# Query's and value's last 64 channels as one stage per image, in place of two narrow column-tiled stages

**Profiler page.** One profiled execution on the slowest core, in us unless ns is written; L12 is line 12 of the kernel. 1 busy time (PEld: TensorE's weight loads), 2 busy tenths in 40 slices (PEclk: granted clock), 3 DMA queues, 4 the chain that ended last, 5 costly groups with the idle time before them and its releaser, 6 DMA issues.

```text
span 1127.3 us, 19101 instructions
## 1 busy us (share of the span) xinstructions
PE 1034.4 (92%) x5643; PEld 702.2 (62%) x5694; DVE 978.2 (87%) x2859; ACT 879.5 (78%) x2167; POOL 789.7 (70%) x919
## 2 busy tenths in 40 slices
PE   5886999999999999999999999999999999887965
PEld 4664776666757576766667575767676676453622
DVE  0679767999989898999999898989999999788686
ACT  3546758797989888897979798888979886866545
POOL 4346375878788787878787887878787887665334
PEclk9988899999999999999999999999999999999979
DMA  8111000101001010101010010101010000000000
GB/s 347 51 44 43 1 27 27 50 5 48 24 19 53 10 62 10 61 10 58 5 65 6 20 51 10 62 10 61 10 62 1 24 9 17 12 21 13 16 13 23
DMA packets 23686, 41.14 MB, mean 36 GB/s; under 512 B 3648, under 2 KB 20384, under 8 KB 21280
## 3 DMA queue, kind: packets, MB, share of 16 engines
q1 hardware_dynamic: 23584, 39.93, 10.4%
HBM read 31.02 MB, written 7.99 MB: 35 GB/s over the span
## 4 chain that ended last, share of the span: by engine, by line
DVE 37%; PE 23%; ACT 21%; issue 8%; POOL 8%; DMA 2%; SPq 0%; DVEq 0%; POOLq 0%; ACTq 0%
DVE bank L2278 8%; PE bank L575 6%; ACT xh L1312 3%; PE bank L607 3%; ACT y_sb L1321 3%; ACT early L1298 3%; DVE y_f L2561 2%; DVE ya L2541 2%; DVE st_a L2336 2%; DVE bank L2268 2%; PE bank L609 2%; PE bank L618 2%; PE bank L617 2%; ACT prod L1298 2%; ACT sq_f L1375 2%
## 5 line engine op out<-in xcount | busy, mean ns | idle before, releaser
L2278 DVE SCALAR_TENSOR_TENSOR bank<-padA,c_col,bank 128x406 f32<-128x406 f32 x560 | 358.4, 640 | 8.8
L575 PE MATMUL bank<-x_sb,w_emb 128*128 128x392 f32 x576 | 218.6, 508 | 4.6 <-ACT padB L1239 1.8
L1298 ACT ACTIVATE prod<-padB,c_col 128x196 f32<-128x196 f32 x432 | 176.1, 452 | 20.2 <-DVE padB L2290 15.0
L575 PEld LDWEIGHTS bank<-x_sb,w_emb 128*128 128x128 f32 x576 | 100.9, 192 | 61.5 <-issue 10.1
L1298 ACT ACTIVATE early<-padB,c_col 128x196 f32<-128x196 f32 x288 | 118.4, 448 | 5.2 <-POOL accB L3578 5.1
L3544 POOL TENSOR_TENSOR yg<-y_f,c_gout 128x512 f32<-128x512 f32 (+2 forms) x73 | 92.8, 1272 | 38.8 <-DVE y_f L2561 38.8
L553 PE MATMUL bank<-accA,w_sq 128*128 128x196 f32 x256 | 67.7, 346 | 14.3 <-POOL accB L3578 11.2
L3560 POOL TENSOR_TENSOR prod<-prod 128x392 f32<-128x392 f32 x48 | 49.0, 1022 | 41.3 <-ACT prod L1298 41.3
L2541 DVE SCALAR_TENSOR_TENSOR ya<-th,bank 128x512 f32<-128x512 f32 (+2 forms) x73 | 49.7, 680 | 25.7 <-ACT th L1370 25.6
L724 PE MATMUL bank<-w_in,xq 128*128 128x512 bf16 (+2 forms) x252 | 66.5, 380 | 5.7 <-ACT xq L1364 3.1
L3563 POOL TENSOR_TENSOR prod<-prod 128x392 f32<-128x392 f32 x48 | 48.8, 1016 | 32.3 <-ACT prod L1298 32.3
(11 more groups left out here) (320 smaller groups left out, 2985.3 us busy)
## 6 DMA issues: line engine op xcount, KB each, us to landing
x_sb<-xt SPq DMA_DIRECT2D x16, 1176.0 KB, 5.3
out<-o_sb SPq DMA_DIRECT2D x64, 96.0 KB, 1.9
w_sq<-squares SPq DMA_DIRECT2D x1, 3840.0 KB, 15.8
h_sb<-txt SPq DMA_DIRECT2D x32, 51.8 KB
out<-o_sb SPq DMA_DIRECT2D x32, 48.0 KB, 2.0
h_sb<-txt SPq DMA_DIRECT2D x32, 44.2 KB
w_in<-win SPq DMA_DIRECT2D x1, 1024.0 KB, 17.8
h<-h SPq DMA_DIRECT2D x16, 48.0 KB, 1.9
```

Source lines behind the costliest of these rows:

```text
L575: done = mm(pE[:, 0:2 * N_PATCH], w_emb[:, k, m, :], x_sb[:, k, :], start=k == 0, stop=k == KC - 1)
L1298: made = go(grid(prod[ACC[s] ^ 1][:, k, :]), tap_view(padB[min(s, 2)], SIDE, k), ACT.Copy, scale=tapcol(s, 1, k))
L2278: v.scalar_tensor_tensor(grid(acc if k == TAPS - 1 else run), tap_view(pad, ROWS_A, k), tapcol(s, 0, k), grid(run), ALU.mult, ALU.add).the ...
```

**Old kernel.**

- time before: 1126.78 us, median of 3 (1126.5 to 1127.37)
- profiled execution: 1129.06 us, its span 1127.3 us, mean granted clock 0.979
- TensorE busy: 1034.4 us (92%)
- VectorE busy: 978.2 us (87%)
- ScalarE busy: 879.5 us (78%)
- GpSimd busy: 789.7 us (70%)

**Task.**

```python
def _mlp(x, w1, b1, w2, b2):
    h = jax.nn.gelu(x @ w1 + b1, approximate=False)
    return h @ w2 + b2
q = _mlp(x, qw1, qb1, qw2, qb2)      # x: tokens after layernorm, D = 192
k = _mlp(x, kw1, kb1, kw2, kb2)
v = _mlp(x, vw1, vb1, vw2, vb2)
scores = jnp.einsum('bid,bjd->bij', q, k) / SCALE
scores = scores * mask               # band of 64
y = jnp.einsum('bij,bjd->bid', scores, v)
```

**Change tried.** The narrow stages of query and value are gone. A stage rest_query_value makes, for each image, a tile with the query's last 64 channels in one half of the partitions and the value's in the other: one full matmul and one row tile per image. The first image's tile has the query above and the value below (kept in hq), the second's the other way round (kept in hv), so scores and values read other halves. The weights are put together once, in the set-up, by small copies into free blocks of the query's weights, and the biases into two new columns. Units are renumbered, and the key's first layer, which keeps its narrow stage, now comes ahead of the query's. ScalarE has the same number of evictions, renamed and reordered alike. The drain's and the first turns' lists change in the same way; they are left out here.

```diff
@@ -57,7 +57,7 @@
 AA, B0A, B1A, AB0, AB1, BB = range(6)
 
 
-U_XT, U_Q1, U_K1, U_V1, U_K2, U_V2, U_SC, U_Y = 0, 3, 6, 9, 12, 15, 18, 20
+U_XT, U_K1, U_Q1, U_V1, U_QV, U_K2, U_V2, U_SC, U_Y = 0, 3, 6, 8, 10, 12, 15, 18, 20
 UNITS = 23
 ACT_UNITS = 18
 EMB_BB, EMB_GA, EMB_LA = range(3)
@@ -199,7 +199,7 @@
         hq, hk, hv = sb("hq", [P, 3, T]), sb("hk", [P, 3, T]), sb("hv", [P, 3, T])
         k2 = sb("k2", [P, 3, T])
         v_sb = sb("v_sb", [P, TILES, 2, D])
-        c_qk = sb("c_qk", [P, 9])
+        c_qk = sb("c_qk", [P, 11])
         r_key = sb("r_key", [P, TILES, 2])
         sc0 = sb("sc0", [P, 2, 2 * P])
         sc1 = sb("sc1", [P, 2, P + ROWS[2]])
@@ -372,6 +372,9 @@
             return h_sum, (pair * H_LAYERS + layer - F1_) * B_SUMS
 
         HALF = (slice(0, DB), slice(DB, P))
+
+
+        pair_rest = (hq, hv)
         ACC = {G_: 1, L_: 1, F1_: 0, F2_: 0, F3_: 0}
 
         EARLY = [(t_haar, haar), (w_glob, w1w), (c_col[:], cols),
@@ -600,13 +603,23 @@
                 dst = [unit_bank(a, u0 + c)[:, 0:T] for c in range(2)]
                 for c in range(2):
                     unit_free(a, u0 + c)
-                    if u0 == U_Q1 and c == 0:
+                    if u0 == U_K1 and c == 0:
                         took(a, U_XT + 2)
-                    if u0 == U_K2 and c == 0 and first(a):
-                        pe.wait_ge(s_qkw, QK_STEPS)
                     mm(dst[c], w[:, AA, :], src[:, c, :], start=True, stop=False)
                 for c in range(2):
                     mm(dst[c], w[HALF[c], B0A + c, :], src[HALF[c], 2, :], start=False, stop=True).then_inc(at_full, 1)
+
+            def rest_query_value(a):
+
+                w = w_sq[:, SQUARES.index("qw1")]
+                dst = [unit_bank(a, U_QV + c)[:, 0:T] for c in range(2)]
+                for c in range(2):
+                    unit_free(a, U_QV + c)
+                    if c == 0 and first(a):
+                        pe.wait_ge(s_qkw, QK_STEPS)
+                    mm(dst[c], w[:, AB0 + c, :], xT[:, c, :], start=True, stop=False)
+                for c in range(2):
+                    mm(dst[c], w[HALF[c], BB, :], xT[HALF[c], 2, :], start=False, stop=True).then_inc(at_full, 1)
 
             def mlp_half(a, name, u0, src):
 
@@ -634,10 +647,10 @@
                     for img in range(2):
                         dst = unit_bank(a, U_V2 + 2)[0:n, img * D:(img + 1) * D]
                         mm(dst, hv[:, img, tok_cols(2)], w_v2[:, 0, :], start=True, stop=False)
-                        done = mm(dst, hv[:, 2, tok_cols(2)], w_v2[:, 1 + img, :], start=False, stop=True)
+                        done = mm(dst, pair_rest[img][:, 2, tok_cols(2)], w_v2[:, 2 - img, :], start=False, stop=True)
                     done.then_inc(at_full, 1)
                     return
-                took(a, U_V1 + 2)
+                took(a, U_QV + 1)
                 unit_free(a, U_V2)
                 unit_free(a, U_V2 + 1)
                 for t in range(2):
@@ -646,8 +659,8 @@
                            start=t == 0, stop=False, skip_group_check=True)
                 for t in range(2):
                     for img in range(2):
-                        done = mm(unit_bank(a, U_V2 + img)[:, t * D:(t + 1) * D], hv[HALF[img], 2, tok_cols(t)],
-                                  w_v2[HALF[img], 1 + img, :], start=False, stop=True, skip_group_check=True)
+                        done = mm(unit_bank(a, U_V2 + img)[:, t * D:(t + 1) * D], pair_rest[img][HALF[1 - img], 2, tok_cols(t)],
+                                  w_v2[HALF[1 - img], 2 - img, :], start=False, stop=True, skip_group_check=True)
                         if t == 1:
                             done.then_inc(at_full, 1)
 
@@ -668,7 +681,7 @@
                 for t, at, n in SCORE_PARTS:
                     for img in range(2):
                         done = mm(unit_bank(a, U_SC + img)[0:ROWS[t], at:at + n], k2[HALF[img], 2, tok_cols(t)],
-                                  hq[HALF[img], 2, t * P:t * P + n], start=False, stop=True, skip_group_check=True)
+                                  pair_rest[img][HALF[img], 2, t * P:t * P + n], start=False, stop=True, skip_group_check=True)
                         if t == 2:
                             done.then_inc(at_full, 1)
 
...
@@ -908,21 +925,19 @@
                 if on[3]:
                     layer_F2(it - 3)
                 if on[4]:
-                    mlp_wide(it - 4, 'qw1', U_Q1, xT)
+                    mlp_wide(it - 4, 'kw1', U_K1, xT)
                 if on[6]:
                     rounded_token_transposes(it - 6, 4)
                 if on[1]:
                     embed_chunk(it - 1, EMB_GA, range(0, 2))
                 if on[4]:
-                    mlp_half(it - 4, 'qw1', U_Q1, xT)
+                    mlp_half(it - 4, 'kw1', U_K1, xT)
                 if on[6]:
                     ffn_in(it - 6, 4)
                 if on[4]:
-                    mlp_wide(it - 4, 'kw1', U_K1, xT)
+                    mlp_wide(it - 4, 'qw1', U_Q1, xT)
                 if on[1]:
                     embed_chunk(it - 1, EMB_GA, range(2, 4))
-                if on[4]:
-                    mlp_half(it - 4, 'kw1', U_K1, xT)
                 if on[2]:
                     layer_L(it - 2)
                 if on[4]:
@@ -932,7 +947,7 @@
                 if on[1]:
                     embed_chunk(it - 1, EMB_GA, range(4, 6))
                 if on[4]:
-                    mlp_half(it - 4, 'vw1', U_V1, xT)
+                    rest_query_value(it - 4)
                 if on[6]:
                     ffn_out(it - 6, 3)
                 if on[4]:
...
@@ -1254,6 +1265,11 @@
                 go(dst[:, c, :], unit_bank(a, u0 + c)[:, 0:T], func,
                    bias=colA(name) if c < 2 else colB(name)).then_inc(at_act, 1)
 
+            def rest_out(a, c):
+                took(a, U_QV + c)
+                go(pair_rest[c][:, 2, :], unit_bank(a, U_QV + c)[:, 0:T], ACT.Gelu,
+                   bias=c_qk[:, 9 + c:10 + c]).then_inc(at_act, 1)
+
             def keys_out(a, c):
                 took(a, U_K2 + c)
                 go(k2[:, c, :], unit_bank(a, U_K2 + c)[:, 0:T], ACT.Identity,
@@ -1513,7 +1529,7 @@
                 if on[1]:
                     products(it - 1, G_, range(0, 1))
                 if on[4]:
-                    mlp_out(it - 4, U_Q1, hq, 'qb1', ACT.Gelu, 0)
+                    mlp_out(it - 4, U_K1, hk, 'kb1', ACT.Gelu, 0)
                 if on[1]:
                     products(it - 1, G_, range(1, 2))
                     products(it - 1, G_, range(2, 3))
@@ -1523,13 +1539,13 @@
                 if on[1]:
                     products(it - 1, G_, range(4, 5))
                 if on[4]:
-                    mlp_out(it - 4, U_Q1, hq, 'qb1', ACT.Gelu, 1)
+                    mlp_out(it - 4, U_K1, hk, 'kb1', ACT.Gelu, 1)
                 if on[1]:
                     products(it - 1, G_, range(5, 6))
                 if on[3]:
                     products(it - 3, F3_, range(0, 1))
                 if on[4]:
-                    mlp_out(it - 4, U_Q1, hq, 'qb1', ACT.Gelu, 2)
+                    mlp_out(it - 4, U_K1, hk, 'kb1', ACT.Gelu, 2)
                 if on[3]:
                     products(it - 3, F3_, range(1, 2))
                     products(it - 3, F3_, range(2, 3))
@@ -1540,7 +1556,7 @@
                 if on[6]:
                     round_hidden(it - 6, 3)
                 if on[4]:
-                    mlp_out(it - 4, U_K1, hk, 'kb1', ACT.Gelu, 0)
+                    mlp_out(it - 4, U_Q1, hq, 'qb1', ACT.Gelu, 0)
                 if on[6]:
                     if it - 6 in LEFT:
                         round_tokens(it - 6, par, 5)
@@ -1557,19 +1573,19 @@
                 if on[1]:
                     products(it - 1, G_, range(8, 9))
                 if on[4]:
-                    mlp_out(it - 4, U_K1, hk, 'kb1', ACT.Gelu, 1)
-                    mlp_out(it - 4, U_K1, hk, 'kb1', ACT.Gelu, 2)
+                    mlp_out(it - 4, U_Q1, hq, 'qb1', ACT.Gelu, 1)
+                    mlp_out(it - 4, U_V1, hv, 'vb1', ACT.Gelu, 0)
                 if on[2]:
                     loc_out(it - 2)
                 if on[6]:
                     mean_square(it - 6, 4, par)
                 if on[4]:
-                    mlp_out(it - 4, U_V1, hv, 'vb1', ACT.Gelu, 0)
+                    mlp_out(it - 4, U_V1, hv, 'vb1', ACT.Gelu, 1)
                 if on[6]:
                     rounded_hidden(it - 6, 3)
                 if on[4]:
-                    mlp_out(it - 4, U_V1, hv, 'vb1', ACT.Gelu, 1)
-                    mlp_out(it - 4, U_V1, hv, 'vb1', ACT.Gelu, 2)
+                    rest_out(it - 4, 0)
+                    rest_out(it - 4, 1)
                 if on[2]:
                     products(it - 2, F1_, range(0, 1))
                 if on[6]:
...
@@ -2618,7 +2634,16 @@
                 v.tensor_copy(c_qk[top, 0:1], pT[1][top, 1:2])
                 v.tensor_copy(c_qk[low, 1:2], pT[1][low, 1:2])
```

(121 more changed lines are left out.)

**Forecast.** The prediction took TensorE to bound the thirteen full turns: 9.6 us saved, less 3 for PSUM bank waits, plus 0.4 from the drain, gives 7 us, so 1119.8 us, with 1115.5 to 1125 in 8 cases of 10.

**Effect.** New time over old: 1.0070, so slower.

The changed kernel takes 1133.6 us (median of four runs, 1133.13 to 1138.32) where the kernel before takes 1126.69 (with a fourth run beside the three of the table above). The ratio is 1.0070, with a 95% interval of 1.0043 to 1.0097: slower by about 6.9 us. In a second comparison, on another occasion, it took 1134.85 against 1128.86, ratio 1.0056 (1.0042 to 1.0070). So it is 6 to 7 us slower, where 7 us faster was forecast.

A forecast was written before the change was run, and what follows sets the result against it.

The forecast's parts named there:

- The price of the stages: In each full turn two narrow stages removed (2.68 us), one wide-built stage added (1.94 us): 0.74 us saved, 9.6 over thirteen.
- TensorE bounds the turn: In the thirteen full turns TensorE, busy 58.55 of 60 us, sets the pace; VectorE leaves 3.6 us.
- The failed term: Full turns: value's wide stage and key's second product wait for PSUM banks, 0.2 to 0.3 us a turn, about 3 us.
- The failed step: In the drain's three pairs TensorE is padded with dummy products, so the removal gains little: 0 to 1 us.
- The way to the other side: Full turns: late ScalarE evictions make TensorE wait over 0.9 us, net loss 0.16 a turn, 1129 us; slower given 0.08.

**Why the prediction was wrong.**

The forecast was 7 us faster, the result 6.9 us slower. The main cause: the narrow stages of query and value were not only work, they were the work that TensorE did while ScalarE emptied PSUM's two banks and while, in the last three pairs of images (the drain), the feed-forward's results came from ScalarE and VectorE. Taking them out exposed those waits, and in the full turns they ate the whole gain (1.14 us of waits against 0.93 a turn), and the drain lost some 6 us. With one ScalarE eviction moved up in the turns and the old stages put back for the last three pairs, the kernel took 1124.62 us where the kernel before takes 1128.86 and the change 1134.85 on the same chip. That is 10.2 us between the change and its repaired form, with the new stage in all thirteen turns of both.

- **The price of the stages held.** The forecast had TensorE save 0.74 us a turn. The new stage, put at 1.94 us, takes 1.93 us once its bank wait is removed. The removal itself was worth a little more, 0.93 us, as the two embedding stages beside it became 0.1 us shorter each.
- **TensorE bounds the turn.** True at 61.9 us: the 0.54 us of wait that one moved eviction removed shortened the turn by 0.53. But only to 61.41 us. With the next wait of TensorE removed as well, by an embedding product moved behind the new stage, the turn stayed there, ScalarE's wait for GpSimd's sums had grown from 0.3 to 2.2 us a turn, and TensorE waited longer for VectorE (8.3 us in ten turns in place of 5.9). So of the 0.74 forecast (9.6 us in all) no more than 0.41 under the old 61.82, 4.9 us over twelve turns, was shown to be within reach.
- **The failed term: 0.2 to 0.3 us a turn for the two PSUM banks.** It was 1.14 us. The two places that the estimate named, value's wide stage and the key's second layer, came to 0.60, and 0.54 lay in the new stage, which it had not named. The forecast asked only when the banks that value's and the key's stages use come free, and took ScalarE to read each out soon after it is full. Value's second bank was full at 566.99 us and read from 569.00 to 569.54, as ScalarE's list had 1.5 us of other work ahead of it. The kernel before had a narrow stage of 1.34 us, which needs the other bank only, ahead of the next work for this one. The turn went from 61.82 to 61.94 us.
- **The failed step: a gain of 0 to 1 us from the drain's three pairs.** They lost 9.4 us in the profiled execution, about 6.4 without the two added stretches at half clock. The forecast saw that TensorE has slack there and concluded that a removal is worth nothing. It did not ask what stood in the slack's place. The place of one removed narrow stage of 1.35 us is filled by a wait in each pair: 1.54 us for a feed-forward copy of ScalarE in pair 13, 1.71 and 2.05 us for VectorE in pairs 14 and 15. The new stage takes 0.6 us more than the narrow one in whose place it stands. Behind it, in pair 13, the feed-forward's next copy stands after the new stage's eviction in ScalarE's list, and TensorE waits 0.89 us for it; in pair 15 it waits 1.10 us in the same way. With the old stages and order in the drain alone, the kernel took 1131.92 us, ratio 1.0026 to the kernel before, against 1.0056 and 1.0070 for the change: 3 to 5 us less. With value's second eviction moved up in the turns, the ratio is 1.0020 with the new drain and 0.9968 with the old one: 0.52%, 5.9 us.
- **The way to the other side had the mechanism of the turns.** The forecast's rival, with 8% for slower, named ScalarE's fixed order and put waits of over 0.9 us a turn on value's wide stage, the new stage and the key's second layer. These came to 1.14, by value's second eviction rather than its first, and the turn lost 0.12 us where it said 0.16. It gave 1129 us, as it left the drain out.

That ScalarE can't pass a waiting instruction is what the copy at 1051.92 us shows: its input was there at 1048.75, and the engine idled 2.77 us for the eviction ahead of it, whose stage was still running. The Trainium skill, in PSUM — Partial Sum Buffer, section "Engine vs sequencer instructions", says that ScalarE's, VectorE's and GpSimdE's queues are strict FIFO. By that rule the copy has to wait, and the trace agrees.

The Trainium skill, in TensorEngine Tiling (Array Packing), section "Gotcha 1: PSUM Pressure", says that row tiling increases the pressure on PSUM, as different row tiles write to different banks. The trace agrees: the new stage's two row tiles, one per image, fill one bank each. Its evictions start at 571.18 and 571.61 us, after its end at 571.08, where the narrow stage held one bank and left the other to be emptied.

What the drain's loss is made of stays open in part. By the rows, 1.9 of some 6.4 us is the new stage's greater length in three pairs. Moving the held copies alone ahead of the evictions removed the waits of 0.89 and 1.10 us, and yet the kernel took 1134.18 us, ratio 1.0051 (1.0036 to 1.0066), not told apart from the change. Five of its eight runs had a granted clock of 0.974 to 0.977. The other three, at 0.978 or 0.979, took 1131.46 to 1132.56 us, so up to 2 us may be hidden there. The old drain as a whole is shown to be worth 3 to 6 us; its split between the lost cover, the longer stage and the held copies is not.

**What to carry to other kernels.**

Before a stage is removed from the engine that sets the pace, list what it overlaps: each wait of the stages after it that now comes due earlier, and when the other engine's fixed list will serve it. With two banks in turn, a stage that fills both can't be done with its second half until the other engine has read both. So the evictions ahead of it belong early in that engine's list (moving one up gave 0.53 us a turn), and a copy that another chain needs must not stand behind the eviction of a stage that is still running. A drain or fill written out by hand needs its own check: here the new drain turned a gain of 4 us (1124.62 against 1128.86) into a loss (1131.23 against 1128.4).

**What the runs showed of the hardware that was not expected.**

The granted clock fell to half in two stretches in and just ahead of the drain in which TensorE was busy throughout, at the same places in two executions of the change on different occasions. The profile of the kernel before has full clock there. Busy time by engine, clock, DMA share and GB/s last; the first profile of the change, then the second:

```profile
900.60:904.00 3.40, 3.40 (x21) 3.17 (x20) 1.97 (x4) 1.96 (x5) 3.23 (x6) 0.55 0.00 0
...
992.70:996.10 3.40, 3.40 (x12) 1.88 (x9) 3.31 (x8) 0.07 (x1) 3.23 (x5) 0.54 0.21 61
```

```profile
900.30:903.70 3.40, 3.40 (x22) 3.09 (x21) 1.82 (x4) 1.81 (x5) 3.23 (x6) 0.57 0.01 0
...
992.40:995.80 3.40, 3.40 (x11) 1.76 (x9) 3.31 (x8) 0.00 (x0) 3.23 (x5) 0.56 0.19 59
```

The clock falls from 2.4 to 1.2 GHz, and each stretch costs between 1.3 and 1.6 us: the scores stage in the first takes 4.34 us (899.76 to 904.10) where before it took 2.72 (899.87 to 902.59), and the new stage in the second takes 3.31 us (993.03 to 996.34) where in pair 13 it takes 1.99. Ahead of the first TensorE was busy 15.96 of 16.6 us; ahead of the second it had just waited 1.71 and 0.80 us. The other runs of the first comparison, 1133.1 to 1133.6 us with a mean clock of 0.980 in place of 0.976, suggest that not every execution has both. What brings the stretches about isn't shown.
